# Unread bf16 products on TensorE at three places of a path-and-experts kernel

## The edit

A helper issues products of a constant of ones with itself, 128 rows by 512 columns of bf16, into a PSUM bank; nothing reads them, and the next use of each bank starts afresh. Twelve are put between the weight split and the wait for the path, behind a wait for the thirteenth kept block of the walk. Eight are put behind the path's turns. Fifty are put ahead of the first tile's turn, behind a wait for the scatters of the last but one group.

```diff
+            def keep_busy(to, count):
+
+                for _ in range(count):
+                    te.matmul(to[:, :], ones_h[:, :], ones_h[:, :].unsqueeze(1).to_broadcast([P, 4, P]), start=True, stop=True)
+
+            pe.wait_ge(sig["block_kept"], NCH * SEG - 3)
+            keep_busy(bank[0], 12)
             pe.wait_ge(sig["path_done"], 1)
             te.transpose(bank[7][0:T, 0:B], path_in[:, OFF:OFF + T], ident[0:B, 0:B])
             te.transpose(bank[7][0:T, B:2 * B], path_in[:, OFF + 1:OFF + 1 + T], ident[0:B, 0:B]).then_inc(sig["path_t_done"], 1)
...
+            keep_busy(bank[0], 8)
             pe.wait_ge(sig["path_read"], 1)
             pe.wait_ge(sig["normed"], 3)
...
             pe.wait_ge(sig["table_ready"], 1)
             pe.wait_ge(sig["lo_kept"], 2 * E * CHUNKS)
+            pe.wait_ge(sig[f"scattered{(NG - 2) % SETS}"], GT * 16 * len(range((NG - 2) % SETS, NG, SETS)))
+            keep_busy(bank[6], 50)
```

## The program it belongs to

```python
# x (32, 256, 256), ctx (32, 77, 256), f32
x = x + align(ctx, layernorm(x))   # dynamic time warping: distances, cost table, path
                                   # walked backwards; ctx rows summed onto the x rows
x = x + ffn(layernorm(x))          # 8 experts, each token goes to the best one
def ffn(xt):                       # 8192 tokens
    probs = softmax(xt @ Wr + br); gate, idx = max(probs), argmax(probs)
    xn = layernorm(xt) * ln_g + ln_b
    h = relu(xn @ W1[idx] + b1[idx])
    return (h @ W2[idx] + b2[idx]) * gate
```

## The kernel as it stood

| what | value |
|---|---|
| time, median of 3 runs | 865.75 us (865.59 to 865.95) |
| profiled execution, its own time | 864.1 us |
| its span in the trace | 862.3 us |
| TensorE matmul busy | 662.3 us, 77% of the span |
| VectorE busy | 637.9 us, 74% |
| ScalarE busy | 444.2 us, 52% |
| GpSimd busy | 283.3 us, 33% |
| chain that ended last: PE, DVE, POOL | 53%, 21%, 10% of the span |

### Its profile

One profiled execution on the slowest core, in us unless ns is written; L12 is line 12 of the kernel. 1 busy time (PEld: TensorE's weight loads), 2 busy tenths in 40 slices (PEclk: granted clock), 3 DMA queues, 4 the chain that ended last, 5 costly groups with the idle time before them and its releaser, 6 DMA issues.

```text
span 862.3 us, 18713 instructions
## 1 busy us (share of the span) xinstructions
PE 662.3 (77%) x5073; PEld 546.3 (63%) x5074; DVE 637.9 (74%) x1969; ACT 444.2 (52%) x1057; POOL 283.3 (33%) x434
## 2 busy tenths in 40 slices
PE   3767774007886567750599999999999999999993
PEld 2656553003332266540498988898898989989883
DVE  7999867399998879884467777777777777777762
ACT  3888759446787534431344444444444444444440
POOL 5466644156640005777012222222222222222111
PEclk9999958557999777775699999999999999999997
DMA  4657762751022063785301111111111111111100
GB/s 157 188 166 212 174 157 44 141 181 17 16 75 75 0 189 111 244 269 188 110 26 32 52 50 50 49 49 42 48 30 48 49 49 50 51 51 51 29 10 1
DMA packets 74265, 76.10 MB, mean 88 GB/s; under 512 B 25896, under 2 KB 67821, under 8 KB 73966
## 3 DMA queue, kind: packets, MB, share of 16 engines
q1 hardware_dynamic: 65078, 49.90, 21.8%
q0 software_dynamic: 6944, 17.01, 5.6%
q10 hardware_dynamic: 2176, 8.39, 3.2%
HBM read 52.16 MB, written 23.22 MB: 87 GB/s over the span
## 4 chain that ended last, share of the span: by engine, by line
PE 53%; DVE 21%; POOL 10%; issue 6%; DMA 4%; ACT 2%; SPq 2%; DVEq 0%; POOLq 0%; ACTq 0%
PE bank L1322 8%; PE bank L1323 8%; PE bank L1324 8%; PE bank L1340 8%; PE bank L1341 8%; PE bank L1339 8%; POOL sorted_rows L524 7%; DVE work L956 4%; DVE work L880 3%; DMA w_mem<-in_x 3%; POOL work L507 2%; PE bank L1306 2%; PE bank L1206 1%; SPq L328 1%; DVE w_mem L802 1%
## 5 line engine op out<-in xcount | busy, mean ns | idle before, releaser
L720 ACT ACTIVATE work<-bank,b_s,relu_scale 128x256 f32<-128x256 f32 x312 | 159.0, 560 | 202.3 <-PE bank L1324 199.4
L533 POOL DMA_INDIRECT out<-work x78 | 86.5, 1109 | 355.0 <-DVE work L1162 334.3
L1322 PE MATMUL bank<-work,w_mem 128*128 128x256 f16 x624 | 170.9, 274 | 1.1 <-DVE work L1135 1.1
L1323 PE MATMUL bank<-work,w_mem 128*128 128x256 f16 x624 | 170.9, 274 | 0.0
L1324 PE MATMUL bank<-work,w_mem 128*128 128x256 f16 x624 | 170.8, 274 | 0.0
L1341 PE MATMUL bank<-w_mem 128*128 x624 | 170.2, 273 | 0.0
L1340 PE MATMUL bank<-w_mem 128*128 x624 | 170.2, 273 | 0.0
L1339 PE MATMUL bank<-w_mem 128*128 x624 | 170.1, 273 | 0.0
L1145 DVE CAST w_mem<-work 128x512 f16<-128x512 f32 x156 | 66.4, 426 | 116.6 <-ACT work L720 115.2
L1147 DVE TENSOR_TENSOR w_mem<-work,w_mem 128x512 f16<-128x512 f32 x156 | 108.0, 692 | 5.4
L1240 PE MATMUL bank<-w_mem,diag 128*128 128x512 f32 x128 | 70.6, 635 | 20.2 <-ACT w_mem L627 10.1
(11 more groups left out here) (218 smaller groups left out, 1298.1 us busy)
## 6 DMA issues: line engine op xcount, KB each, us to landing
work<-sorted_rows SPq DMA_DIRECT2D x39, 260.0 KB, 2.7
w_mem<-in_x SPq DMA_DIRECT2D x32, 256.0 KB, 3.4
w_mem<-in_L_ffn_W ACTq DMA_DIRECT2D x8, 1024.0 KB, 7.0
w_mem<-in_L_ffn_W SPq DMA_DIRECT2D x8, 1024.0 KB, 9.1
work<-in_x SPq DMA_DIRECT2D x6, 1024.0 KB, 7.0
w_mem<-in_ctx SPq DMA_DIRECT2D x32, 77.0 KB
b_all<-in_ctx SPq DMA_DIRECT2D x8, 308.0 KB
sorted_rows<-pad_rows SPq DMA_DIRECT2D x9, 260.0 KB, 3.6
```

What stands on the lines that cost most here:

```text
L533: gp.indirect_dma_start(out_rows, bass.IndirectOffsetOnAxis(ap=tile_in[:, q, t, C_ID:C_ID + 1].bitcast(I32), axis=0), y_o[:, q % OUTS, t, ...
L720: last = sc.activation(h_f[:, j, (c % 2) * TR:(c % 2 + 1) * TR], bank[1 + j][:, (c % 2) * TR:(c % 2 + 1) * TR], ACT.Relu, bias=b1_s[:, bas ...
L1322: te.matmul(to, hi, x_hi[:, u, d, :], start=(d == 0), stop=False)
L1323: te.matmul(to, hi, x_lo[:, u, d, :], start=False, stop=False)
```

## Forecast, written ahead of the run

Ahead of the first tile VectorE's walk, GpSimd's scatters and two transfers set the time, then TensorE. Savings of 1.8 + 2.0 = 3.8 us off 865.75 gave 862.0 us, range 861.0 to 864.2 us.

## Timing with the edit

Change in run time: -0.32%.

Over twenty executions each, the median is 864.65 us with the change (861.71 to 869.33) and 867.20 us before (863.99 to 870.17). The ratio is 0.9968, with a 95% interval of 0.9955 to 0.9980: 2.6 us less by the medians, 2.8 us (1.7 to 3.9) by the ratio. The three executions that gave 865.75 us lie in the lower part of the twenty.

A forecast was written before the change was run, and what follows sets the result against it.

The forecast's parts named there:

- the twelve hold the clock: Ahead of the path: twelve products start near 301 us, find the clock up and, with the eight, hold it.
- the fifty give their full sum: Ahead of the first tile: turns fall from 1.10 to 0.44 us, first products lose 1.5 us, about 2.0 us together.
- TensorE's pieces ahead of the first tile lie on the chain: Ahead of the first tile: TensorE is not the limit, but its short pieces on the chain run at half clock.
- time won there stays won: From the first tile on: TensorE itself is the limit, so an earlier start stays earlier to the end.
- the first path products lose 1.65 us: At the path: products taking 5.34 us at mean clock 0.69 would take 3.7 us at full clock.
- the path's turns would gain 0.2 us: At the path, ahead of its first products: the turns themselves give perhaps 0.2 us.
- The first place: From the path's turns and products through VectorE to GpSimd: scatters start about 1.8 us earlier.
- the clock might not rise under the fifty: Ahead of the first tile: fifty take 20 us, delay first turns 5 us, about 869 us; slower by over 0.2%: 0.04.
- a fall in the gap: Between the fifty's end and the first tile's turns: the clock may fall, giving less than about 2.0 us.
- the forecast 3: Ahead of the first tile: the fifty end near 415, 3 us before the first turns at 418.31.

## Looking back

### Why the prediction was partly wrong

The main cause of the measured outcome is that short TensorE pieces on the chain, the first path products and the first tile's turns and products, mostly run at full instead of half clock behind the unread products. The traces put about half of the gain at each place. From the walk's last copy (VectorE's last step of following the path backwards) to the first scatter, three traces without the unread products there took 26.18, 26.52 and 27.20 us, and four with the twelve and the eight 25.25, 25.01, 24.73 and 26.08 us: 1.37 us less on the mean. From the centring of the first tile to the last read of results, three traces without the fifty took 431.34, 431.85 and 431.37 us, and four with them 431.07, 429.58, 429.51 and 429.63 us: 1.57 us less on the mean. Together that is 2.9 us, where the timed executions show 2.8 us (1.7 to 3.9). By the ratios, the kernel was about 1.2 us faster with the twelve and the eight alone (2.5 less to 0.2 more) and about 1.0 us with the fifty alone (2.2 less to 0.3 more). Neither is clear of zero by itself, so that each place gains is shown by the traces and not by these times.

Two steps failed, that the twelve hold the clock and that the fifty give their full sum, and the time they were counted from was too low. Step by step:

- That TensorE's pieces ahead of the first tile lie on the chain, and that time won there stays won: held. The stretch from the first scatter to the first tile's centring was 86.2 to 86.8 us in traces without the fifty and 86.2 to 87.4 us in those with them as changed, so neither the earlier start nor the fifty products show a cost there that stands out from its variation.
- That the first path products lose 1.65 us: held where the clock was up, with 3.69 us instead of 5.34. The stretch that holds them, from VectorE's first read of the turned path to the first scatter, shrank by 1.68 us on the mean of the traces, in spite of one trace in four in which the clock fell under them.
- That the twelve, started near 301 us, would find the clock up and hold it, because it showed 0.75 from 300 to 304 us: this failed, and the reading was wrong. The 0.75 was a mean over a fall: the clock of the kernel before was 1.00 until near 302.0 us and 0.50 after it. With the twelve it fell in three of four traces all the same, 0.9 and 1.3 us into them and in one 0.3 us before they began. They then took 4.0 to 4.5 us instead of 2.8 us and outlasted the walk.
- So the gain at this place came in another way than was argued, and in part by luck. In those three traces the unread products ran through the half-clock stretch, and the clock was up again before the path products began. In the one trace in which the clock held through all twenty, it fell 0.8 us into the path products instead, and they took 5.38 us.
- That the path's turns would gain 0.2 us: this failed too. In those three traces they started 0.6 to 1.1 us after the walk's last copy instead of 0.25 us, and VectorE could read the turned path 0.3 us later on the mean of the four. With seven in place of twelve the turns started after 0.25 us again. The first place, put at 1.8 us, thus gave 1.37 us.
- That the fifty give 2.0 us: the mechanism and the size were right where the clock held. In three of four traces the stretch from the centring on was 1.9 to 2.0 us below the mean of the three without the fifty. In the fourth the clock fell half a microsecond into the first products, and 0.45 us was left. The prediction allowed for a fall in the gap, but put the likeliest case at the full sum, and 1.57 us came on the mean.
- That the clock might not rise under the fifty, so that they take 20 us: didn't happen. They took 13.2 to 13.8 us in all four traces and held no turn back by more than 0.1 us. They ended 0 to 1.4 us ahead of the first turns instead of the forecast 3, with 4.6 to 5.8 us at half clock where 3.3 was assumed.
- The forecast was 3.8 us less; 2.6 to 2.8 us is what came. The stated time of 862.0 us missed by 2.65 us: some 1.2 us of that is the smaller gain, and 1.45 us that it was counted from 865.75 us, the median of three executions, while twenty executions of the kernel before gave 867.20 us. The range was as narrow as if that starting point were certain.

The clock's timing differs between executions of unchanged code. The first path products without unread products ahead of them took 5.34, 5.69 and 6.35 us in three traces. The Trainium skill, TensorE: Matmul & The Clock Gate, section "What's actually happening", says that the number of matmuls which a kernel runs at half clock changes from run to run. The three traces agree, with 3.4, 4.1 and 5.4 us of these products at half clock.

What stays open: how often the clock falls under each place, and what decides it. Four traces each are too few for a rate, and no run here made the clock hold in every execution.

### What to carry to other kernels

Unread products ahead of a short piece on the chain can give back part of that piece's time at half clock, here 1.4 and 1.6 us at a place on the mean of the traces, but not in every execution. Make them end before the work they precede can start even if they run at half clock: twelve that fitted ahead of the path at full clock held the chain up by as much as 0.9 us when the clock fell. Cut a stretch finely before reading its mean clock: 0.75 over 4 us was not a clock that is up, but one that fell in the middle. Judge an effect of this size by the stretch in which it acts and over several traces: here the 7 us by which an untouched stage varies made one pair of spans show the opposite sign.

### What was not expected of the hardware

- The granted clock can fall after TensorE has become busy again. It fell 0.9 us into the twelve products after 2.53 idle us, half a microsecond into the first tile's products, and 0.8 us into the path products after 1.93 idle us. In the first of these places it also fell where nothing was issued: in seven of the eight traces, with products there or without, 1.7 to 4.0 us ahead of the walk's last copy.
- Much the same work between the fifty and the first product, 1.2 to 1.3 us of turns, ended differently: after gaps of 3.0, 3.3 and 4.0 us the clock held (1.00 under the first 28 products of the last), and after 4.45 us it fell (0.50 from the sixth or so on, for 3.5 us). The longest gap is the one that fell, but four traces do not show that its length decides.
- The stage of the 32 samples, the same in all kernels here, ended at times up to 7 us apart.
